# Routed SwiGLU and int8 layer: turning three more gated products by DMA, moving a register load, and another owner for a tile's sum

## The diff under test

The gated products of pairs 3, 4 and 5 are turned by DMA transposes as well, in place of TensorE. VectorE's load of a pair's tile number into a register stands directly behind the gated product of the next pair, ahead of the weights' reduction, of the scaling of a finished tile and of the low part. Tile 13 is summed by GpSimd in the tail in place of VectorE; tiles 12 and 13 no longer get the bias on the chip and are scattered with an add; GpSimd's order in the tail is sum 13, scatter 13, bias of 15, scatter 14, scatter 15.

```diff
--- before.py
+++ after.py
@@ -218,6 +218,9 @@
 
         BY_DVE, BY_DVE_LAST = 4, T - 4
 
+        SUMMED_BY_DVE = [T - 4, T - 2, T - 1]
+
+        BIASED = range(T - 2, T)
         BIAS_STEPS = range(3, 7)
 
         BY_DMA = 6
@@ -225,12 +228,18 @@
         def normed_at(s):
 
             return [t for t in range(BY_DVE, T) if s == t - (2 if t < BY_DMA else 3)]
+
+        def wait_summed(eng, i):
+            if i in SUMMED_BY_DVE:
+                eng.wait_ge(o_dve, SUMMED_BY_DVE.index(i) + 1)
+            elif i >= 0:
+                eng.wait_ge(R["o"], i + 1 - len([n for n in SUMMED_BY_DVE if n < i]))
 
         def w_at(e0, part, j, f, n):
             return wt[:, bass.ds(e0 + (part * K + j) * D + f, n)]
 
 
-        A_DMA = range(6, 18)
+        A_DMA = range(3, 18)
 
         def pe_before(j):
             return j - len([i for i in A_DMA if i < j])
@@ -369,7 +378,6 @@
 
             def biased(i):
                 gp.wait_ge(R["x1"], i + E + (i == L))
-                after(gp, o_dve, i - 2 - BY_DVE_LAST)
                 gp.tensor_tensor(x1b[i % 3], xg[:, i, :], bias_row[:, :], ALU.add).then_inc(R["x1b"], 1)
 
             def rounded(i):
@@ -391,12 +399,11 @@
                 rows = bass.IndirectOffsetOnAxis(ap=row_of[:, i:i + 1], axis=0)
                 if i == 0:
                     gp.wait_ge(biased_out, 16 * len(BIAS_STEPS))
-                if i < BY_DVE_LAST:
-                    gp.wait_ge(R["o"], i + 1)
+                wait_summed(gp, i)
+                if i not in BIASED:
                     gp.indirect_dma_start(out_rows, rows, o_[i % 4], None, bounds_check=N - 1,
                                           compute_op=ALU.add).then_inc(scattered[i % 4], 16)
                 else:
-                    gp.wait_ge(o_dve, i - BY_DVE_LAST + 1)
                     gp.indirect_dma_start(out_rows, rows, o_[i % 4], None, bounds_check=N - 1,
                                           oob_is_err=False).then_inc(scattered[i % 4], 16)
 
@@ -411,8 +418,6 @@
                                      ALU.mult, ALU.add).then_inc(ffn_rounded, 1)
 
             for s in range(J):
-                if BY_DVE_LAST <= s - 5 < T:
-                    biased(s - 5)
                 if s == 0:
                     x_rstd(3)
                     x_norm(3)
@@ -436,10 +441,12 @@
             biased(L - 1)
             x1_rstd(L - 1)
             rounded(L - 1)
+            summed(L - 2)
+            x1_rstd(L)
+            scatter(L - 2)
             biased(L)
-            x1_rstd(L)
-            for i in range(L - 2, T):
-                scatter(i)
+            scatter(L - 1)
+            scatter(L)
             for b in range(4):
                 gp.wait_ge(scattered[b], 16 * (T // 4))
 
@@ -1122,10 +1129,7 @@
 
             def second_scaled(i):
                 dve.wait_ge(R["xs"], i + 1)
-                if i - 2 < BY_DVE_LAST:
-                    after(dve, R["o"], i - 1)
-                else:
-                    dve.wait_ge(o_dve, i - 1 - BY_DVE_LAST)
+                wait_summed(dve, i - 2)
                 for h, cols in enumerate(HALVES if i == L else [slice(0, D)]):
                     dve.wait_ge(R["acc"], i + 1 + h)
                     dve.scalar_tensor_tensor(out=yt[i % 2][:, cols], in0=ps_acc_last[h] if i == L else ps_acc, scalar=xs[:, i:i + 1],
@@ -1140,9 +1144,12 @@
 
             def summed(i):
                 dve.wait_ge(R["yt"], i + 1 + (i == L))
-                dve.wait_ge(R["x1b"], i - BY_DVE_LAST + 1)
+                x1 = xg[:, i, :]
+                if i in BIASED:
+                    dve.wait_ge(R["x1b"], i - BIASED[0] + 1)
+                    x1 = x1b[i % 3]
                 dve.wait_ge(scattered[i % 4], 16 * (i // 4))
-                dve.tensor_tensor(o_[i % 4], yt[i % 2], x1b[i % 3], ALU.add).then_inc(o_dve, 1)
+                dve.tensor_tensor(o_[i % 4], yt[i % 2], x1, ALU.add).then_inc(o_dve, 1)
 
             def ffn_steps():
                 dve.wait_ge(ffn_in, 32)
@@ -1188,14 +1195,14 @@
                     pair_scales()
                 if s == 0:
                     masks()
+                if 0 < s:
+                    tile[s - 1] = load_tile(s - 1)
                 if s == 3:
                     ffn_steps()
                 if 0 <= s - 6 < T:
                     second_scaled(s - 6)
                 if s in A_DMA:
                     a_low(s)
-                if 0 < s:
-                    tile[s - 1] = load_tile(s - 1)
 
             summed(L - 3)
             a_low(J - 1)
@@ -1210,7 +1217,6 @@
             x1_amax(L)
             x1_scale(L)
             last_rounded()
-            summed(L - 2)
             second_scaled(L - 1)
             summed(L - 1)
             second_scaled(L)
```

## What the kernel has to compute

```python
# x: (4, 512, 512), 2048 rows of 512; ctx: 4 experts of 512x512; expert_ids from token ids
h = layernorm(x)
for e in range(4):                        # Wg = Wu = Wd = ctx, f32
    g = silu(h @ ctx[e].T)
    y = (g * (h @ ctx[e].T)) @ ctx[e]
    out = where(expert_ids == e, y, out)
x = x + tanh(g_xattn) * out
h = layernorm(x)
x_q = round(h / (max|h| / 127)); w_q = round(w / (max|w| / 127))   # int8, by row
x = x + tanh(g_ffn) * ((x_q @ w_q.T) * x_scale * w_scale + bias)
```

## The kernel as it stood

| | |
|---|---|
| median of 3 runs | 163.52 us (162.77 to 163.88) |
| the profiled execution | 162.82 us, span 160.9 us |
| PE busy | 145.5 us (90%) |
| DVE busy | 121.7 us (76%) |
| ACT busy | 102.4 us (64%) |
| POOL busy | 112.7 us (70%) |
| chain that ended last | PE 68%, DVE 17%, issue 4%, POOL 3%, ACT 3% |
| mean granted TensorE clock | 0.986 |

### Its profile

How to read it: one execution, slowest core, us unless ns; L and a number is a source line. 1 busy time by engine, 2 the same in 40 slices (tenths; PEclk the granted TensorE clock), 3 DMA queues, 4 the chain that set the end, 5 groups by cost and what they waited for, 6 DMA issues and landing times.

```text
span 160.9 us, 2988 instructions
## 1 busy us (share of the span) xinstructions
PE 145.5 (90%) x795; PEld 76.2 (47%) x804; DVE 121.7 (76%) x260; ACT 102.4 (64%) x205; POOL 112.7 (70%) x140
## 2 busy tenths in 40 slices
PE   6896789999997999999999999999999999999900
PEld 2484445555552555444444444444444444466400
DVE  4736789879586757798888988988768777799930
ACT  6958849598784698769778787654544545534400
POOL 6342677787839634359999999959559598888640
PEclk9999999999999999999999999999999999999995
DMA  4897649675794697446997977977754744815040
GB/s 173 312 311 197 251 93 351 174 219 145 225 367 133 187 202 267 96 82 91 123 124 139 135 107 128 143 110 135 102 79 75 109 76 58 127 10 126 2 164 32
DMA packets 32303, 24.05 MB, mean 150 GB/s; under 512 B 24736, under 2 KB 24736, under 8 KB 32288
## 3 DMA queue, kind: packets, MB, share of 16 engines
q1 hardware_dynamic: 28816, 15.47, 38.3%
q0 software_dynamic: 3328, 8.39, 27.5%
q10 hardware_dynamic: 144, 0.01, 0.1%
HBM read 9.71 MB, written 8.39 MB: 112 GB/s over the span
## 4 chain that ended last, share of the span: by engine, by line
PE 68%; DVE 17%; issue 4%; POOL 3%; ACT 3%; DVEq 1%; POOLq 0%; ACTq 0%
PE ps_ya L727 9%; PE ps_h L702 9%; PE ps_h L704 9%; PE ps_ya L732 9%; PE ps_h L703 9%; PE ps_ya L728 9%; PE ps_ya L774 7%; DVE wt L956 4%; PE ps_q L761 2%; PE ps_x L621 2%; POOL out_dram L400 2%; DVE ffn_max L1149 1%; DVE sil L1107 1%; ACT wt L473 1%; DVE a_t L1120 1%
## 5 line engine op out<-in xcount | busy, mean ns | idle before, releaser
L702 PE MATMUL ps_h<-wt,x_t 128*128 (+1 forms) x76 | 28.8, 379 | 0.5 <-DVE x_t L977 0.5
L703 PE MATMUL ps_h<-wt,x_t 128*128 (+1 forms) x76 | 28.8, 379 | 0.0
L704 PE MATMUL ps_h<-wt,x_t 128*128 (+1 forms) x76 | 28.8, 379 | 0.0
L727 PE MATMUL ps_ya<-wt,a_t 128*128 (+1 forms) x72 | 27.3, 379 | 1.2 <-DVE a_t L1120 1.1
L728 PE MATMUL ps_ya<-wt,a_t 128*128 (+1 forms) x72 | 27.3, 379 | 0.0
L396 POOL DMA_INDIRECT out_dram<-ctx_sb,row_of x12 | 22.0, 1830 | 2.3 <-issue 2.3
L1064 DVE SCALAR_TENSOR_TENSOR xg<-ps_ya,y_coef,xg 128x512 f32 (+1 forms) x18 | 13.5, 750 | 11.5 <-PE ps_ya L732 9.8
L335 POOL DMA_INDIRECT xg<-in_x_dram,row_of x16 | 16.1, 1004 | 6.2 <-issue 3.8
L732 PE MATMUL ps_ya<-wt,a_t 128*128 (+1 forms) x72 | 18.6, 379 | 0.0
L534 ACT ACTIVATE ctx_sb<-xg,mv 128x512 f32<-128x512 f32 x16 | 11.5, 721 | 11.1 <-DVE mv L1080 9.3
L344 POOL TENSOR_TENSOR rs<-ve,half 128x1 f32<-128x1 f32 x16 | 12.0, 751 | 9.2 <-DVE ve L967 5.0
(11 more groups left out here) (177 smaller groups left out, 305.1 us busy)
## 6 DMA issues: line engine op xcount, KB each, us to landing
out_dram<-bias_row SPq DMA_DIRECT2D x4, 1024.0 KB, 5.8
ctx_sb<-in_ctx_dram SPq DMA_DIRECT2D x3, 1024.0 KB, 8.4
ctx_sb<-in_ctx_dram SPq DMA_DIRECT2D x2, 512.0 KB, 3.9
ffn_sb<-in_L_ffn_weight_dram SPq DMA_DIRECT2D x1, 1024.0 KB, 6.2
a_t<-a_nat SPq DMA_TRANSPOSE x24, 3.4
xg<-in_x_dram,row_of POOLq DMA_INDIRECT x16, 3.7
bias_in<-in_L_ffn_bias_dram SPq DMA_DIRECT2D x1, 256.0 KB, 6.4
out_dram<-ctx_sb,row_of POOLq DMA_INDIRECT x16, 5.5
```

The source lines that it names most:

```text
L702: pe.matmul(to, x_hi, hi, start=(k == 0), stop=False)
L703: pe.matmul(to, x_lo, hi, start=False, stop=False)
L704: mm = pe.matmul(to, x_hi, lo, start=False, stop=(k == K - 1))
L727: pe.matmul(ps_y, a_hi, w_at(e0, 0, k, 0, D), start=(k == 0), stop=False)
```

## On the chip

| | before | after |
|---|---|---|
| median of 5 runs | 163.14 us (162.77 to 163.88) | 166.78 us (166.34 to 167.84) |
| profiled execution, span | 162.82, 160.9 us | 166.78, 165.0 us |

The account below looks back on a forecast made before the run. TensorE was taken to set the pace in the steady steps, and a chain through VectorE, ScalarE and GpSimd's scatters to end the tail. 163.5 - 0.2 (steps) + 0.8 (tail) = 164.1 us, range 162.5 to 165.3.

Parts of the forecast that it names:

- a gain of 0.2 us in the steps: Steps 3 to 6: three turns leave TensorE, 1.3 us, but a late quantized tile 0 leaves a gain of only 0.2 us.
- a loss of 0.8 us in the tail: Tail: scatters with an add and GpSimd's new order start the last scatter near 155.8 us instead of 154.98.
- The wait of 1.08 us ahead of pair 3's second product stays.: Step 3: VectorE's 2.2 us weights reduction and tile load keep TensorE waiting; pair 3's low part adds about 0.2 us.
- The turned parts land in 2.4 us, just in time.: Steps 3 to 5: DMA-turned parts should land about 2.4 us after their issue, in time for TensorE.
- ScalarE is about 1.1 us later and tile 0 some 0.6 us late.: ScalarE makes pair 5's high part before the integer weights; TensorE, 0.7 us earlier, finds quantized tile 0 0.6 us late.
- The expected delay of tile 14's rounding: Tail: the first scatter with an add, 1.83 us on GpSimd against 1.0, delays tile 14's rounding 0.25 us.
- the 0.70 us of slack: Tail: GpSimd's 0.70 us of slack before tile 14's rounding, which the first scatter with an add uses up.

## Looking back

### Why the forecast missed

The change made the kernel 2.2% slower (163.14 to 166.78 us). Forecast were 164.1 us, as a gain of 0.2 us in the steps and a loss of 0.8 us in the tail. The step that failed most is the first: with the old tail put back, the turns and the load's new place together still made the kernel 1.2% slower, about 2.0 us, in place of 0.2 us faster. The tail lost 1.6 us, twice its term.

**The main cause: the DMA turns of pairs 3 to 5 cost 1.7%, about 2.8 us.** With them alone put back on TensorE the kernel stood at a ratio of 1.0052 to the kernel before, in place of 1.0222. They took 1.3 us of turns from TensorE, but the start of the int8 work is set by ScalarE. It works its queue in order, and the changed kernel has the high part of pair 5 there ahead of the integer weights. There ScalarE waited 1.05 us for VectorE's gated product, and the int8 product of tile 0 waited 0.82 us for its quantized input. With 1.8 us of another wait taken from TensorE (a bias write left out), that product still started at 64.96 us in place of 64.86. With ScalarE's high part moved behind the integer weights, the later steps came 1.0 to 1.3 us earlier; pair 4's first turned part also landed after 3.7 us there in place of 5.7, so this gain belongs to both. ScalarE quantized tile 0 at 62.21 us with the turns put back, at 62.73 with its high part moved and at 63.93 in the changed kernel: 1.2 of 1.7 us are the order in its queue.

The other 0.5 us comes through GpSimd, as far as the rows show. In steps 3 and 4 GpSimd works on the integer weights twice, scaling a diagonal and rounding; this took 1.96 and 3.58 us, in place of 1.41 and 3.16 with the turns put back, and the normalized tile behind them, for which ScalarE waited, came 1.0 us later. VectorE's low parts of pairs 3 and 4, now read from two tiles in SBUF, ran beside them; that of pair 4 took 1.07 us, that of pair 5 only 0.69. This was not tried alone. Up to 94 us the delay grows further, and GpSimd has no idle time to make it up: TensorE waited for its rounding at 87.59 us. How that growth divides was not taken apart.

Point by point:

- *"The wait of 1.08 us ahead of pair 3's second product stays."* Wrong. The load's time was taken as the same in any place. With its new place alone in the kernel before, the kernel was 0.6% faster and the wait fell to 0.15 us. With this gain in, the DMA turns had more to destroy, so the base of the sum was off by 1 us, in the direction that would have made the kernel faster.
- *"The turned parts land in 2.4 us, just in time."* Right for pair 3. Wrong for pair 4, whose first part took 5.7 us (3.7 us with ScalarE's high part of pair 5 moved). In the changed kernel a 1 MB bias write of the same queue is issued 2.7 us ahead of it, and without that write the parts took 2.5 us. But it cost nothing by itself: without the write tile 0's product started at 64.96 us all the same.
- *"ScalarE is about 1.1 us later and tile 0 some 0.6 us late."* The mechanism was right and the size near: the quantization came 1.34 us later than before and TensorE waited 0.82 us. The failed step is what came of it. The forecast set this wait against an earlier TensorE and stopped there. TensorE's lead, 1.4 us at pair 3, had gone into the wait for pair 4 by then, and GpSimd's lag was added: the offset to the kernel before grew from 0.43 us at tile 0 to 1.35 us at 94 us.
- *"The tail loses 0.8 us."* Right in direction; it lost 1.6 us (1.0% in time). The expected delay of tile 14's rounding did not come: GpSimd was ready 1.09 us ahead. Part of that slack is TensorE's own wait for pair 17; with the turns put back, and no such wait, GpSimd was ready only 0.17 us ahead, so most of the 0.70 us of slack was used up as forecast. The missed term is VectorE's sum of tile 14, taken as 0.7 us and measured at 2.38 us, because GpSimd's bias add of tile 15 now ran at the same moment. With the bias add moved ahead of the scatter of tile 13, the sum took 0.75 us and the tail 1.2 us less. The Trainium skill, page "SBUF — State Buffer", section "Who interferes with whom", says that a VectorE instruction with two SBUF inputs contends with a GpSimd instruction that reads SBUF. The trace agrees: both instructions have two SBUF inputs and both were stretched (2.38 against 0.69 us, 1.80 against 1.27 us), and the sum that ran beside the issue of an indirect DMA was not (0.75 us).

**What stays open.** In the changed kernel TensorE waited 1.0 us for the turned low part of pair 17, which landed 5.4 us after its issue; it had no such wait before, nor with the DMA turns put back. A like wait of 0.8 to 1.1 us for the low part of pair 16 or 17 stood in four of the five profiles of kernels with the DMA turns, and not always at the same pair; with ScalarE's high part of pair 5 moved there was none. Why turns in steps 3 to 5 should bring it was not tried.

### What to carry to other kernels

Before work is taken from the busiest engine, find what will set the next start once it comes earlier: look in the engines' in-order queues for a wait that the new way puts ahead of something already nearly late. Look where a register load stands: here its place behind an instruction of 0.75 us in place of one of 0.18 us was worth 1.0 us. When an order is changed in a tail, look which pairs of VectorE and GpSimd instructions with SBUF inputs will now coincide.

### What the runs showed of the hardware

- In step 3 a register load on VectorE delayed the next instruction by 0.39 to 0.58 us behind a gated product of 0.75 us, and by about 1.6 us behind a reciprocal of 0.18 us.
- A VectorE sum with two inputs in SBUF took 2.38 us next to a GpSimd add with two such inputs, which took 1.80 us in place of 1.27, and 0.75 us next to the issue of GpSimd's indirect DMA.
- Two DMA transposes took 5.7 and 4.1 us from issue to landing with a 1 MB write issued 2.7 us ahead on the same queue, and 2.4 and 2.5 us with that write left out. In one other kernel with the same order of issues the first took 3.7 us.
- With that write left out, TensorE was idle for 2.97 us before tile 0's product; its granted clock was then 0.51 on average from 65 to 68 us, the lower of its levels (1.2 GHz), and 1.00 again from 68 to 72 us; three matmuls of that product took 1.48 us in place of 0.81. In the changed kernel, whose waits were 1.80 and 0.82 us, the clock stayed at 1.00 over the same stretch.
